# New tables of turns for a hybrid attention and expert kernel on one core

**Trace summary.** How to read it: one execution, slowest core, us unless ns; L and a number is a source line. 1 busy time by engine, 2 the same in 40 slices (tenths; PEclk the granted TensorE clock), 3 DMA queues, 4 the chain that set the end, 5 groups by cost and what they waited for, 6 DMA issues and landing times.

```text
span 654.5 us, 12850 instructions
## 1 busy us (share of the span) xinstructions
PE 559.3 (85%) x4352; PEld 422.2 (65%) x4352; DVE 405.5 (62%) x1066; ACT 266.6 (41%) x613; POOL 219.2 (33%) x205
## 2 busy tenths in 40 slices
PE   2657799899998999996897579899999899989596
PEld 2455479576666676675686457866666766657385
DVE  6957585774547854667966467576455774566431
ACT  3211332176651566622321232227664266761142
POOL 6441174201345012454464125510234401345023
PEclk9865799699999999999999579969999999999799
DMA  8000000000000000000001000000000000000000
GB/s 283 12 1 1 3 1 1 2 1 2 2 1 2 2 1 2 1 19 17 2 1 33 6 2 1 1 2 1 2 1 1 2 1 1 2 1 18 4 1 16
DMA packets 6665, 7.32 MB, mean 11 GB/s; under 512 B 696, under 2 KB 5824, under 8 KB 6336
## 3 DMA queue, kind: packets, MB, share of 16 engines
q1 hardware_dynamic: 6592, 6.38, 3.0%
HBM read 5.33 MB, written 1.05 MB: 10 GB/s over the span
## 4 chain that ended last, share of the span: by engine, by line
PE 63%; DVE 19%; issue 11%; ACT 3%; POOL 3%; DVEq 0%; ACTq 0%; POOLq 0%
PE banks L863 13%; PE banks L918 11%; PE banks L730 7%; PE banks L732 5%; PE banks L731 5%; PE banks L903 4%; PE banks L945 4%; PE banks L745 3%; PE banks L725 2%; POOL x L570 1%; PE banks L797 1%; PE banks L819 1%; DVE big L1319 1%; DVE xhat L1066 1%; PE banks L826 1%
## 5 line engine op out<-in xcount | busy, mean ns | idle before, releaser
L863 PE MATMUL banks<-w,big 128*128 128x128 f32 x1024 | 127.0, 277 | 2.4 <-DVE part L1241 1.2
L863 PEld LDWEIGHTS banks<-w,big 128*128 128x128 f32 x1024 | 121.3, 192 | 10.2 <-issue 4.3
L654 ACT ACTIVATE big<-banks,cols 128x512 f32<-128x512 f32 x128 | 86.6, 702 | 89.6 <-PE banks L732 89.5
L570 POOL TENSOR_TENSOR x<-x,big 128x512 f32<-128x512 f32 x32 | 41.6, 1299 | 180.6 <-DVE x L1232 107.3
L730 PE MATMUL banks<-fxh,w1h 128*128 128x512 f32 x128 | 61.4, 480 | 0.1
L570 POOL TENSOR_TENSOR x<-x,part 128x512 f32<-128x512 f32 x28 | 35.8, 1280 | 67.4 <-DVE part L1241 67.2
L918 PE MATMUL banks<-big 128*64 128x512 f32 (+3 forms) x384 | 57.0, 439 | 1.5 <-DVE big L1287 1.4
L575 POOL TENSOR_TENSOR rr<-ssv,mhalf 128x16 f32<-128x16 f32 x16 | 46.6, 2910 | 34.2 <-DVE ssv L1302 34.0
L1294 DVE TENSOR_TENSOR big<-banks,vpre 128x512 f32<-128x512 f32 x32 | 22.1, 691 | 51.1 <-PE banks L918 50.8
L731 PE MATMUL banks<-fxl,w1h 128*128 128x512 f32 x128 | 52.2, 407 | 0.0
L732 PE MATMUL banks<-fxh,w1l 128*128 128x512 f32 x128 | 52.1, 407 | 0.0
(11 more groups left out here) (226 smaller groups left out, 1106.8 us busy)
## 6 DMA issues: line engine op xcount, KB each, us to landing
x<-in_x SPq DMA_DIRECT2D x4, 256.0 KB, 3.1
big<-in_w1L SPq DMA_DIRECT2D x1, 1024.0 KB, 7.0
w<-in_w2L SPq DMA_DIRECT2D x1, 1024.0 KB, 11.4
result<-xout SPq DMA_DIRECT2D x4, 256.0 KB, 2.3
big<-in_WbvT SPq DMA_DIRECT2D x1, 512.0 KB
wbo<-in_WboT SPq DMA_DIRECT2D x1, 512.0 KB
xn<-in_x SPq DMA_DIRECT2D x2, 256.0 KB, 10.9
wa_all<-in_WaT SPq DMA_DIRECT2D x1, 320.0 KB, 4.9
```

What stands on the lines that cost most here:

```text
L570: pool.tensor_tensor(y[:, :, :], x[:, :, :], part[n % 2], ALU.add).then_inc(k.gives("f_acc"), 1)
L654: act.activation(hbuf[:, i % HBUF, :], bank_of(use)[:, :], ACT.Relu, bias=b1c[:, i:i + 1]).then_inc(drained(use), 1)
L863: ins = mm(bank_of(use)[:, cs(c)], hbuf[:, i % HBUF, cs(c)], w2[:, i, :], start=(i == 2 * n), stop=(i > 2 * n))
```

**Timings so far.**

| what | value |
|---|---|
| time, median of 3 runs | 654.6 us (654.46 to 655.63) |
| profiled execution | 656.28 us, of which the span is 654.5 us |
| TensorE busy | 559.3 us, 85% |
| VectorE busy | 405.5 us, 62% |
| ScalarE busy | 266.6 us, 41% |
| GpSimd busy | 219.2 us, 33% |
| mean granted clock of TensorE | 0.927 |
| chain that ended last | TensorE 63%, VectorE 19%, issue 11%, ScalarE 3%, GpSimd 3% |
| L863 products of `f_moe`, 1024 | 277 ns each |
| L730 first of three in `f_tile`, 128 | 480 ns each; L731 and L732, 407 ns each |
| longest waits of TensorE: xhat, L725 | 20.7 us, 3 times |
| projections of A, L745 on L1076 | 11.9 us, 3 times |
| projections of A, L753 on L1086 | 11.5 us, 4 times |

**Reference program.**

```python
x = x + attn_a(layernorm(x))   # A: q, k, v, g = mixed x times W; exp(rmsnorm(q)), exp(rmsnorm(k));
                               #    state = w * state + k v^T by token; out = sigmoid(g) * S / Z, times Wo
x = x + ffn(layernorm(x))      # F: 8 experts, 128 -> 256 -> 128, all computed, the 2 largest gates kept
x = x + attn_b(layernorm(x))   # B: 16 heads, causal (1 + s + s^2/2) attention, rms norm, times Wo
x = x + ffn(layernorm(x))      # F again, the same weights
```

**Patch.** Only the strings of five slots are made anew; every step, wait, count and buffer is as before. Each string still has the same digits, as often as before. `g1` has one list and is untouched.

```diff
 TURNS = {
-    "first": "0200122111213111111111121111132123212",
-    "a1_f0": "001111011011101100111010001011011101001111111110010022020",
-    "b0_f1": "1010000001000010011101010110000101000111000101110000010000101100110000111000011010000000000002000002"
+    "first": "2000112113131111113112111112122211212",
+    "a1_f0": "011010111011101001100101100010111101100111111110110022020",
+    "b0_f1": "0010000010000100111011011010100001000110000110000101100001101010110001000000110010001000100000200002"
              "0002000",
-    "b1_g0": "1001000001000100110110110101000110010001001001110000010000101011012100000000101100000100010000000000"
-             "0002002",
-    "a0_g1": "100111110012110100111011100100011111010110010111101001220",
+    "b1_g0": "0010000100000101110101101011001100010001000011100001201000010110011000010000101100000100100000000000"
+             "0000202",
+    "a0_g1": "100010111101011110100100001111120010001111111111110102200",
 }
```

**Effect.** The edit cost 1.1% of the run time.

The change made the kernel slower: 661.5 us (median of 4, 659.47 to 663.98) against 654.5 us, a ratio of 1.0107 with a 95% interval of 1.006 to 1.0155, so +7.0 us (3.9 to 10.1). The profiled execution took 663.41 us, its span is 661.7 us.

What follows compares the result with a forecast made beforehand. It took TensorE, busy 85% of the span, to bound the kernel, with gains only where it idles or its clock is down. Terms summed to -12 us; half, -6 us, gave 648.5 us, range 638 to 656.

Steps and rivals of the forecast that it cites:

- First slot: Opening slot: root about 1.1 us later, against about 3.5 us back from w1l and the second row's normalisation; net -2 us.
- (a): First slot: mask steps ahead of the first statistics on GpSimd make the reciprocal root come about 1.1 us later, on the chain.
- (b): First slot: the 2.20 us subtraction for w1l leaves the chain of waits and moves behind level 3.
- (c): First slot: second row's normalisation leaves the place between a_y and a_att; with w1l's move, about 3.5 us back.
- a0_g1: Slot run once: expert work last but for y, normalisation under a_y, -3 us; less F work over the A chain, +1.5 us.
- The strongest way to be slower: Thinned early a0_g1 and later F work in a1_f0 idle TensorE, its clock falls, steps wait on VectorE: 658 us; slower 0.20.
- a1_f0: Slot run twice: level 2 precedes eight F steps, two of three rounds covered, clock holds better; -3 us each, -6 us.
- b0_f1: Slot run twice: F reaches eight steps later, into the tail of B; -1 us each, -2 us.
- b1_g0 and fewer changes of kind: Slot b1_g0 and fewer changes of kind among products (first of three float32r took 480 ns, next 407): -0.5 us, an estimate.
- Taking half of the sum: Whole kernel: filled gaps often open again elsewhere, as VectorE is busy 62%; so -6 us taken of the -12 us.

**Why the prediction was wrong.**

It forecast 648.5 us (638 to 656) and got 661.5. The main cause of the measured outcome is the first slot, where the new order puts VectorE's chain behind and beside GpSimd's work: with the new string of that slot alone the kernel took 4.5 us more (2.7 to 6.2) of the 7.0, with that of a0_g1 alone 2.0 more, and with the other three 0.3 less, 6.2 us in sum. With nothing but the second row's `m_xhat` moved ahead of `a_products` it took 10.1 us more (7.5 to 12.6). The early `m_xhat` is enough for such a loss, but it is not all of it in the new table: put back to the end there, it left 3.9 us (2.1 to 5.6). That VectorE's chain is where the slot lost its time is read from the traces; that running beside GpSimd is what lengthened the instructions is argued from where they are long and where they are short.

- **First slot, -2 us forecast; about +5 measured.** Three terms failed. (a) The early mask was to delay the root by 1.1 us. It did not: begun in idle time, the mask took from 2.65 to 7.09 us instead of 8.71 to 14.72, and the root began at 7.74 us in both kernels. The sum of +1.1 us was about right by luck: the memset of pbuf moved up behind the root and fell on the first row's xhat (the normalised row, made by VectorE), 2.37 us instead of 1.11, and all behind it came 1.26 us later. (b) The 2.20 us of w1l (the low part of w1, made by VectorE) on the chain were counted as gained. They left their place, but the second row's xhat that took it waits 1.40 us for GpSimd and runs 2.06 us. The prediction never looked at what `m_xhat` would do in its new place. Worse, the four lag products of `a_products` then ran beside GpSimd's key products, 3.92 instead of 2.04 us. With `m_xhat` back at the end they still took 3.46 us, because without w1l ahead of them GpSimd's root, and so its key products, came earlier: the saving on w1l went to the memset and to a wait of 0.98 us for ScalarE. (c) The place between `a_y` and `a_att` was to give back over a microsecond. There was nothing to get: `m_xhat` and `s_lo1` of the kernel before ran at 49.82 to 52.7 us, while TensorE was at `a_y` until 54.8 us, and VectorE then stood idle for it. Rden, the last thing that VectorE makes ahead of the levels, came 5.2 us later in sum, and the slot kept all of it.
- **a0_g1, -3 + 1.5 us forecast; +3.44 us in the traces.** The end did get better: from gate to the next `a_mix` 45.5 us instead of 47.3. But the thinned early part, put at +1.5 us for less F work to hide under, was not sized by the chain to F's gate. `a_scale` now stands ahead of `f_xT` on every engine. It needs GpSimd's 1.65 us root, which needs ScalarE's squares, so F's transposes start 12.8 us into the slot instead of 7.3, and the gate comes 22.75 us in instead of 17.57. Of these 5.2 us some 1.4 go with TensorE's clock and not with the string: the 24 projections of A that open the slot took 4.47 us instead of 2.94, and in a trace with the old string where they took 4.42 us the gate came at 18.98 us. Some 1.9 us are the five last instructions of the gate, 0.54 to 0.76 us each instead of 0.19, because `a_qkT` now stands ahead of `f_choose` and so GpSimd's key products run beside them. The other 1.9 us are `a_scale`'s place. With this string alone the time rose by 2.0 us (0.3 to 3.8). With `a_scale` behind `f_tile0` the gate came 3 us sooner and the time was not told apart from before. How much of the 3.44 us is the string's stays open: with the old string the slot took 64.82 to 66.38 us, but 68.93 us in a kernel whose neighbouring slots were changed. The strongest way to be slower named the idle early part of this slot, with 658 us, and the late F work in a1_f0. It expected a falling clock there, but the mean clock was the same in both kernels (0.927 and 0.930), and the smaller of the two losses lay there. The larger one, in the first slot, stood in no way to be slower.
- **a1_f0, -3 us each forecast; -0.34 and +1.17 us in the traces.** The gap between levels 2 and 3 was filled, and no gain can be seen. Levels 2 to 4 were read as following each other bare, but `f_moe7` stood between levels 3 and 4 already. In two traces whose first slots agree, one wait of 1.00 us ahead of level 4 went, but 1.00 us was added ahead of `a_den`, from which F steps had been taken, and 0.78 us ahead of `f_moe7`. The wait of 1.70 us for level 4's copy stayed, and so did the fall of the clock around `a_y`. The first time round this slot took 65.1 to 65.9 us in five traces with the old string, 67.9 us in the sixth, and 66.05 and 67.56 us with the new one: nothing of the 3 us is there, and a difference of one microsecond cannot be read.
- **b0_f1, -1 us each forecast; -1.42 and -1.41 us.** This held: the tail went from 13.67 to 16.00 us busy of 16. **b1_g0 and fewer changes of kind, -0.5 us forecast; -0.04 and -0.01 us.** The slot was as before, and the products cost as before (the first of three 479 instead of 480 ns, the others 405 and 403 instead of 407). Together with a1_f0, the three strings alone gave -0.3 us (-1.8 to 1.2), so b0_f1's gain is read in the slots and cannot be told in the time.
- **Taking half of the sum** stood for gaps that open again. The slots show that this depends on which chain a move lengthens; here it changed the sign, which no halving does.

The blocking fits the Trainium skill, "SBUF — State Buffer", section "Who interferes with whom": VectorE and GpSimd share a port pair that one holds for a whole instruction; a VectorE instruction with two SBUF inputs contends with a GpSimd one that reads SBUF, and so does one in a two-port mode, which `tensor_scalar` can enter, with GpSimd. The traces agree: lag products (two SBUF inputs) took 2.04 us alone and 3.92 us beside key products, xhat (`tensor_scalar`) 1.11 us alone and 2.37 us under a memset. That it is this port was argued from the page, and in which mode xhat ran is not shown; the runs show only the overlap and the lengthening.

**What to carry to other kernels.**

When an order is made anew, ask of each moved step not only what it leaves but what it now stands ahead of, what it waits for there, and what the other engine does meanwhile: here the same four VectorE products took 2.04 us ahead of GpSimd's and 3.92 us beside them. Work that runs under a wait for TensorE costs nothing, as `m_xhat` and `s_lo1` did under `a_y`, and moving it away gains nothing. Durations read from one trace hold for the overlaps of that trace: 1.11 us became 2.37 us when a memset moved. And taking work away from one engine can start another engine's work earlier, on top of what it used to follow.

**What the runs showed of the hardware.**

- **VectorE and GpSimd lengthen each other, and which one pays differs.** Beside GpSimd's key products the four lag products went from 2.04 to 3.92 us, the scan from 1.22 to 1.75 us, and the small instructions (128x32) that end the gate from 0.19 to 0.54 to 0.76 us each. GpSimd's own products of 128x256 took 0.72 to 0.91 us in the first slot of the kernel before and up to 1.64 us in that of the kernel after. In the kernel before it was GpSimd alone that paid for the mask: its 128x64 selects beside VectorE's mixing steps (L1072 and L1076) took 0.59 to 0.72 us, against 0.24 to 0.37 us for all of them in the kernel after, and the four mixing products (L1076) took 2.77 us beside them and 2.74 us without.
- **The same instructions take different times from one execution to the next, slot by slot.** The first slot with the old string took 56.90, 56.94, 59.09 and 60.12 us in four traces. Rden was ready at 35.3 us in the first two and the fourth and at 35.5 us in the third; behind it the first copy of the levels waited 1.45, 1.45, 1.97 and 3.13 us, and what differs is TensorE's clock. In the trace with 56.94 us TensorE's clock fell to 0.50 (1.2 GHz) around 28 us, was back at 1.00 (2.4 GHz) from 32 to 40 us, where the first levels run, and fell again after 40 us. In that with 59.09 us it fell from 22 to 26 us already, was back at 1.00 until 36 us, and then stayed at 0.50 through the levels and `a_y`. In that with 60.12 us it was at 0.50 from 36 us on. So a difference of 2 us in one slot of two traces proves nothing by itself; a step's time on VectorE, or a time up to rden, does.
